# Attention and expert kernel: query operand by partition copies, and row maxima of tiles 5 to 7 from key differences

**Trace summary.** The page is one execution under the profiler, slowest core; times in us unless marked ns, Lnnn a source line. Parts: engine busy times, 40 slices in busy tenths (PEclk is TensorE's granted clock), DMA queues, the critical chain, the costliest instruction groups (busy, mean ns, idle before and its releaser), DMA issues.

```text
span 1182.0 us, 25214 instructions
## 1 busy us (share of the span) xinstructions
PE 1136.2 (96%) x8869; PEld 871.0 (74%) x8869; DVE 962.5 (81%) x1837; ACT 759.7 (64%) x1510; POOL 493.2 (42%) x377
## 2 busy tenths in 40 slices
PE   9989999999999899999989999999999999999997
PEld 4556666565566555655668899999999999999983
DVE  4789877867378998757678899999999999998877
ACT  4466555566655446556844677777777777777741
POOL 2223212112022121110110378777778777778740
PEclk9999999999999999999999999999999999999999
DMA  9580000000001000003030599999999999999988
GB/s 348 204 305 1 10 10 2 10 10 15 10 1 44 11 14 10 11 21 98 24 121 30 181 259 297 304 295 301 296 293 302 298 296 299 298 297 296 293 242 302
DMA packets 75516, 190.96 MB, mean 162 GB/s; under 512 B 11640, under 2 KB 12280, under 8 KB 75184
## 3 DMA queue, kind: packets, MB, share of 16 engines
q1 hardware_dynamic: 45200, 117.64, 29.5%
q0 software_dynamic: 28672, 71.32, 24.4%
q10 hardware_dynamic: 1568, 0.99, 0.3%
HBM read 137.41 MB, written 52.51 MB: 161 GB/s over the span
## 4 chain that ended last, share of the span: by engine, by line
PE 37%; POOL 20%; DVE 13%; issue 13%; DMA 8%; ACT 5%; DVEq 3%; POOLq 0%; ACTq 0%; SPq 0%
POOL acc_dram L779 13%; PE ps L1204 9%; DMA acc_dram<-y,slots 7%; POOL xg L764 7%; PE ps L1189 5%; PE ps L1236 4%; PE ps L1149 4%; PE ps L1111 4%; DVE nmax L1662 2%; PE ps L1174 2%; DVEq L1732 1%; DVE x_lo L1868 1%; PE ps L1221 1%; ACT probs L886 1%; PE ps L1287 1%
## 5 line engine op out<-in xcount | busy, mean ns | idle before, releaser
L779 POOL DMA_INDIRECT acc_dram<-y,slots x128 | 246.2, 1923 | 80.1 <-issue 53.5
L1662 DVE TENSOR_REDUCE nmax<-ps 128x1 f32<-128x512 f32 (+3 forms) x304 | 189.9, 656 | 59.4 <-PE ps L1149 29.8
L886 ACT ACTIVATE probs<-ps 128x512 f32<-128x512 f32 (+1 forms) x320 | 158.8, 555 | 74.1 <-PE ps L1189 72.0
L730 POOL TENSOR_SCALAR_AFFINE_SELECT probs<-probs 128x512 f32<-128x512 f32 x64 | 43.7, 685 | 293.1 <-ACT probs L886 293.1
L764 POOL DMA_INDIRECT xg<-h_dram,slots x128 | 130.6, 1020 | 84.1 <-issue 73.2
L1149 PE MATMUL ps<-kpad,qpT 128*128 128x512 f32 (+3 forms) x384 | 137.1, 429 | 9.5 <-ACT kpad L866 4.6
L1387 PE MATMUL ps<-x_hi,e_gu_hi 128*112 128x256 f32 (+1 forms) x768 | 120.2, 279 | 0.0
L1387 PE MATMUL ps<-x_hi,e_gu_lo 128*112 128x256 f32 (+1 forms) x768 | 119.6, 278 | 0.0
L1189 PE MATMUL ps<-qT,kT 98*128 98x512 f32 (+1 forms) x320 | 110.5, 424 | 4.0 <-ACT probs L886 3.1
L1387 PEld LDWEIGHTS ps<-x_hi,e_gu_hi 128*112 128x112 f32 (+1 forms) x768 | 105.7, 179 | 5.9
L1387 PE MATMUL ps<-x_lo,e_gu_hi 128*112 128x256 f32 (+1 forms) x768 | 109.9, 279 | 0.0
(11 more groups left out here) (237 smaller groups left out, 2392.3 us busy)
## 6 DMA issues: line engine op xcount, KB each, us to landing
e_gu<-in_gate_up SPq DMA_DIRECT2D x64, 704.0 KB, 7.4
e_d<-in_w_down SPq DMA_DIRECT2D x64, 224.0 KB, 4.7
acc_dram<-h SPq DMA_DIRECT2D x2, 4608.0 KB, 22.7
e_d<-in_w_down SPq DMA_DIRECT2D x64, 128.0 KB, 5.4
wmod_b<-in_wmod SPq DMA_DIRECT2D x2, 2048.0 KB, 18.9
xg<-h_dram SPq DMA_DIRECT2D x16, 256.0 KB, 6.5
acc_a<-acc_dram SPq DMA_DIRECT2D x8, 512.0 KB, 9.1
acc_b<-acc_dram SPq DMA_DIRECT2D x8, 512.0 KB, 6.6
```

Of the source, the lines that this page charges most:

```text
L779: pool.indirect_dma_start(out=acc_dram[a], out_offset=bass.IndirectOffsetOnAxis(ap=slots[:, at:at + 1], axis=0), in_=y[e % 2][:, h, :], in ...
L886: act.activation(probs[:, n % PROBS, 2 * pr:2 * pr + 2, off:CW], unit_bank(2 * n + pr)[:, :, off:CW], ACT.Exp).then_inc(s_exp, 1)
L1662: dve.tensor_reduce(nmax[:, 1 if lo else 0, first:first + heads], max_view(n, heads, hi - lo), AX.X, ALU.max, negate=True).then_inc(s_max, 1)
```

**Old kernel.**

- time, median of 3: 1183.49 us (1183.24 to 1183.9)
- span of the profiled execution: 1182.0 us
- TensorE (PE) busy: 1136.2 us, 96% of the span
- TensorE weight loads (PEld) busy: 871.0 us, 74%
- VectorE (DVE) busy: 962.5 us, 81%
- ScalarE (ACT) busy: 759.7 us, 64%
- GpSimd (POOL) busy: 493.2 us, 42%

**Task.**

```python
h = layernorm(x) * (1 + ca) + sa
q = (h @ Wq.T).reshape(B, S, H, hd).transpose(0, 2, 1, 3)
k = h @ Wk.T                      # one head, shared by all 16 query heads
v = h @ Wv.T
q, k = rmsnorm(rope(q), w_qn), rmsnorm(rope(k), w_kn)
scores = where(causal, einsum('bhqd,bkd->bhqk', q, k) * hd ** -0.5, lowest)
out = softmax(scores) @ v         # then rmsnorm over D and @ Wo.T
x = x + ga * out
h = layernorm(x) * (1 + cb) + sb
x = x + gb * (routed_experts(h, top 8 of 64) + shared_mlp(h))
```

**Patch.** The split of the queries into `qs`, the 16 transposes of a tile and the four copies out of their bank are gone. `qpT` (the high part, already there) and a new `qpT_lo` (bank less high part, one VectorE subtraction) are copied by DMA from partitions to partitions into `qT`: 12 copies a tile, issued by SyncE. The negated maxima, high and low, are turned by one transpose, copied by ScalarE and put into the last two rows of `qT` by two more DMAs. The order of the query heads in the weights changes to suit.

For tiles with i of 5 to 7, GpSimd writes differences of neighbouring key tiles. For each head TensorE fills one bank with q·(k_odd - k_even) and another with q·k_even; ScalarE takes the positive part of the first into `above`, and one VectorE instruction adds the second bank to it and reduces over the sum, since max(a, b) = b + positive(a - b). The clearing of the two sum buffers in DRAM moves from SyncE's queue at the start to ScalarE's at m = 24 and 36.

```diff
+            def query_rows(t):                    # SyncE
+                ...
+                for j in range(GH):
+                    heads, part = slice(NG * j, NG * j + NG), slice(HD * j, HD * j + HD)
+                    for r in range(2):
+                        sp.dma_start(dst[HD * r:HD * r + HD, heads, :], hi[part, :, :]).then_inc(s_rows_q[t % 2], 16)
+                sp.wait_ge(s_low, t + 1)
+                for j in range(GH):
+                    heads, part = slice(NG * j, NG * j + NG), slice(HD * j, HD * j + HD)
+                    sp.dma_start(dst[2 * HD:3 * HD, heads, :], lo[part, :, :]).then_inc(s_rows_q[t % 2], 16)
+            def maximum_rows(t):                  # SyncE
+                ...
+                sp.wait_ge(s_nT, t + 1)
+                for a in range(2):
+                    sp.dma_start(qT[q % 2][3 * HD + a:3 * HD + a + 1, t % CT, :, :].bitcast(f32), nmT[H * a:H * a + H, t % 2, :])\
+                      .then_inc(s_rows_q[t % 2], 16)
+            def difference(t):                    # GpSimd, once for every odd tile
+                ...
+                pool.tensor_tensor(dst, own.bitcast(f32), other.bitcast(f32), ALU.subtract).then_inc(s_kdiff, 1)
-            def stack_out(t, q4):                 # ScalarE, 4 a tile
-                act.activation(qT[q % 2][0:QK, GH * q4:GH * q4 + GH, at:at + P],
-                               ps[0:QK, stack_bank(t), :].rearrange("p (g t) -> p g t", t=P), ACT.Copy).then_inc(s_qT, 1)
+            def stack_out(t):                     # ScalarE, 1 a tile
+                act.activation(nmT[:, t % 2, :], ps[0:2 * H, stack_bank(t), 0:P], ACT.Copy).then_inc(s_nT, 1)
+            def positive(t, h):                   # ScalarE
+                act.wait_ge(s_mm, n + 1)
+                ...
+                act.activation(above[:, h % 2, 0:wide], max_view(n, 1, 512)[:, 0, 0:wide], ACT.Relu).then_inc(s_above, 1)
-            def second_high(t):                   # ScalarE
-                act.activation(qs[:, t % 2, :, HD:2 * HD].bitcast(f32r), t2[:, 0:H, :], ACT.Copy).then_inc(s_hi2, 1)
+            def row_max_paired(t, h):             # TensorE
+                pe.wait_ge(*freed(n - MAX_BANKS))
+                pe.matmul(bank[:, :, 0:2 * P], rows_q, kdiff[:, h % GH, :, :], start=True, stop=False)
+                last = pe.matmul(bank[:, :, 2 * P:pairs * P], rows_q, odd, start=False, stop=i % 2 == 0)
+                if i % 2:
+                    last = pe.matmul(bank[:, :, (pairs - 1) * P:pairs * P], ident_b[:, :], bias_b[:, :].unsqueeze(1), start=False, stop=True)
+                last.then_inc(s_mm, 1)
+                pe.wait_ge(*freed(n + 1 - MAX_BANKS))
+                last = pe.matmul(bank[:, :, 0:singles * P], rows_q, even, start=True, stop=i % 2 == 1)
+                if i % 2 == 0:
+                    last = pe.matmul(bank[:, :, (singles - 1) * P:singles * P], ident_b[:, :], bias_b[:, :].unsqueeze(1), start=False, stop=True)
+                last.then_inc(s_mm, 1)
-            def stack(t, q4):                     # TensorE, 4 groups of 4
-                for j in range(GH):
-                    last = pe.transpose(ps[0:QK, stack_bank(t), j * P:(j + 1) * P], qs[:, t % 2, GH * q4 + j, :], ident)
+            def stack(t):                         # TensorE, 1 a tile
+                pe.transpose(ps[0:2 * H, stack_bank(t), 0:P], nm[:, t % 2, :, :].rearrange("p a h -> p (a h)"), ident)\
+                  .then_inc(s_st, 1)
             def split(t, n):                      # VectorE
-                    dve.tensor_copy(q_parts[:, :, 0:HD].bitcast(f32r), t2[:, 0:H, :])
-                    dve.tensor_tensor(q_parts[:, :, 2 * HD:3 * HD].bitcast(f32r), t2[:, 0:H, :], q_parts[:, :, 0:HD],
-                                      ALU.subtract)
+            def row_max_paired(t, h):             # VectorE
+                dve.wait_ge(s_above, paired_before(t) + h + 1)
+                dve.wait_ge(s_mm, n + 2)
+                dve.tensor_tensor_reduce(above[:, h % 2, 0:wide], max_view(n + 1, 1, 512)[:, 0, 0:wide], above[:, h % 2, 0:wide], -1.0, 3e38,
+                                         ALU.add, ALU.min, nmax[:, 0, h:h + 1]).then_inc(s_max, 1)
+            def low(t):                           # VectorE
+                dve.tensor_tensor(qpT_lo[:, t % 2, :, :], ps[:, pack_bank(t), :].rearrange("p (g t) -> p g t", t=P),
+                                  qpT[:, t % 2, :, :].bitcast(f32), ALU.subtract).then_inc(s_low, 1)
             def scores(q, g, kt):                 # TensorE
                 if g == 0 and kt == 0:
-                    pe.wait_ge(s_qT, CT * (q + 1) * NG)
+                    for p in range(2):
+                        pe.wait_ge(s_rows_q[p], 16 * ROW_LOADS * (q + 1))
```

More of the change, by code:

```diff
@@ L130, in build_program @@
         pre.close()
-        qT = [sb(att, f"qT{p}", [P, H, CW], f32r) for p in range(2)]
+        qT = [sb(att, f"qT{p}", [P, CT, H, P], f32r) for p in range(2)]
         probs = sb(att, "probs", [P, PROBS, GH, CW])
@@ L279, in build_program @@
         (s_var, s_rstd, s_xn, s_xT, s_hT, s_q, s_qk, s_square, s_rope, s_ms, s_rr, s_parts, s_pack, s_packT, s_mm,
-         s_max, s_nmax, s_st, s_qT) = (sem("s_" + n) for n in (
+         s_max, s_nmax, s_st, s_nT) = (sem("s_" + n) for n in (
              "var", "rstd", "xn", "xT", "hT", "q", "qk", "square", "rope", "ms", "rr", "parts", "pack", "packT", "mm",
-             "max", "nmax", "st", "qT"))
+             "max", "nmax", "st", "nT"))
+        s_low, s_above, s_kdiff = (sem("s_" + n) for n in ("low", "above", "kdiff"))
+        s_rows_q = [sem(f"s_rows_q{p}") for p in range(2)]
         s_sc, s_exp, s_mask, s_pv, s_on, s_div = (sem("s_" + n) for n in ("sc", "exp", "mask", "pv", "on", "div"))
@@ L285, in build_program @@
         s_wo, s_scaled = sem("s_wo"), sem("s_scaled")
-        s_rec, s_t2, s_hi2 = (sem("s_" + n) for n in ("rec", "t2", "hi2"))
+        s_rec, s_t2 = (sem("s_" + n) for n in ("rec", "t2"))
         s_kv, s_kve, s_exr, s_posr = (sem("s_" + n) for n in ("kv", "kve", "exr", "posr"))
@@ L358, in pieces @@
             width = (i + 1) * P
+            if i >= PAIRED:
+                return 2 * H
             if width <= 512:
@@ L365, in pieces_before, with paired_before, freed @@
             return sum(pieces(k % TPB) for k in range(t))
+        def paired_before(t):
+            return sum(H for k in range(t) if k % TPB >= PAIRED)
+        def freed(n):
+            t = next(t for t in range(NT) if n < pieces_before(t + 1))
+            n -= pieces_before(t)
+            if t % TPB < PAIRED:
+                return s_max, pieces_before(t) - paired_before(t) + n + 1
+            if n % 2 == 0:
+                return s_above, paired_before(t) + n // 2 + 1
+            return s_max, pieces_before(t) - paired_before(t) + n // 2 + 1
         def pieces_at(i, h):
@@ L381, in max_view, with paired_due @@
             return bank[:, :, 0:width]
+        def paired_due(m):
+            t, h = divmod(m, H)
+            return [(t, h)] if 0 <= t < NT and t % TPB >= PAIRED else []
         def keys(q):
@@ L508, in build_program @@
                            "logits": 30, "out": 29}
-        STACK_IN_Z, STACK_STEP = 4, 1
+        STACK_IN_Z = 4
+        ROW_LOADS = 3 * GH + 2
+        QROWS_AT = 8, 0
+        QROWS_MOVED = (-9, -2, -10) + (0,) * 13
+        CLEAR_AT = 24, 36
+        ROWS_OUT_AT, CLEAR_ROWS_AT = 2, 30
         STACK_MOVED = (3, 2, 2, 1, -1, 0, 0, -1, -1, -1, 0, 1, 0, 0, 1, 1)
@@ L523, in stack_due @@
         def stack_due(m):
[L525 to L530, removed]
+            return [t for t in range(NT) if m == AT["stack"] + STACK_MOVED[t] + t * H]
         def stack_bank(t):
@@ L539, in due, with query_rows_due, differences_before @@
             return [(t, n) for t, n in found if 0 <= n < steps]
+        def query_rows_due(m):
+            return [t for t in range(NT) if m == t * H + QROWS_AT[t % CT] + QROWS_MOVED[t]]
+        def differences_before(t):
+            return sum(k % TPB % 2 for k in range(t))
         def chunk_due(m, part):
@@ L593, in _, with rows_out, clear_rows @@
             sp.dma_start(steps[:, :, :], numbers).then_inc(s_steps, 16)
[L595 to L605, removed]
+            def rows_out():
+                sp.wait_ge(s_rows, 1)
+                for n in range(4):
+                    sp.dma_start(rows_dram[:, n * D:(n + 1) * D], mod_rows[LANE * n:LANE * n + B, :]).then_inc(s_rows_out, 16)
+                sp.wait_ge(s_rows_out, 64)
+                sp.dma_start(mods[:, 0, 0, :], rows_dram[0, 0:D].unsqueeze(0).to_broadcast([P, D])).then_inc(s_gate, 16)
+                sp.dma_start(mods[:, 1:3, 0, :], rows_dram[0, D:3 * D].rearrange("(n d) -> n d", d=D).unsqueeze(0)
+                             .to_broadcast([P, 2, D])).then_inc(s_gates, 16)
+                sp.dma_start(mods[:, :, 1, :], rows_dram[1, 0:3 * D].rearrange("(n d) -> n d", d=D).unsqueeze(0)
```

(131 more changed lines are left out.)

91 lines of the change are left out of this document (46 added, 45 removed).

**Outcome.** New time over old: 1.0389, so slower.

| | before | after |
|---|---|---|
| time, median of 4 | 1183.61 us | 1229.68 us (1228.24 to 1232.44) |
| ratio after to before | | 1.0389, 95% interval 1.0374 to 1.0404 |
| span of the profiled execution | 1182.0 us | 1230.7 us |
| PE busy | 1136.2 us | 1140.5 us |
| DVE busy | 962.5 us | 917.8 us |

What follows compares the result with a forecast made beforehand. The prediction took TensorE as the limit for most stretches of the attention part. From 1183 us it took 37 net off TensorE's work and 8 of its waits, and added 5 for new links: about 1143 us, range 1118 to 1170.

Steps and rivals of the forecast that it cites:

- The new links: ScalarE between product and bank, small DMAs before each chunk's first score, clearing moved among the first copies: about 5 us added.
- The paired maxima of tiles 5 to 7: Six tiles' maxima: 384 matmuls for 272, 5 us allowed on TensorE; VectorE loses about 45 us, ScalarE gains 53 us.
- The return: In the attention part, relief of VectorE and changed ScalarE work should return perhaps 8 us of TensorE's waits.
- The cutting: Paired maxima in six tiles keep their columns but need 384 matmuls for 272; 5 us allowed for the extra ones.
- the forecast 45 us: VectorE's work in its six fullest tiles: one reduction per head goes, a two-operand one replaces the other; about 45 us less.
- Removing the transposes: TensorE, attention part: 256 transposes at 0.158 us go, 40 us, with about 4 us of waits; 16 return, 2.5 us.
- the 39.8 of 40 us: TensorE's busy time from 270 to 310 us, read as TensorE being the limit for most stretches of the attention part.
- The strongest way to the other side: ScalarE holds pairs' banks, TensorE stands 0.5 us for each of 96 heads, late copies as much; near 1190 us; slower 0.08.

**Why the prediction was wrong.**

The kernel was forecast at 1143 us and took 1229.68, slower than before instead of faster. The main cause is a stall at the start: the copies that bring the query operand across partitions go through SyncE's in-order list, and the two that the first score needs stood behind other copies while 9 MB of clearing filled the DMA engines. All compute engines stood from 80 to 90 us, TensorE 22.8 us in all. With the order of the list changed alone the kernel took 1210.51 us, with the clearing moved alone 1208.52 us, with both 1207.99 us. That is 22 of the 46 us. Another 15.5 us are the paired maxima of tiles 5 to 7, and 8 to 9 us are left with both gone, where the prediction had a gain of 37 us from the removed transposes.

- **The new links were to cost about 5 us in all (ScalarE between product and bank, small copies ahead of each first score, the clearing moved among the first copies).** This is the step that failed most. The prediction named the clearing and priced it without asking what stands in front of the waited-for copy in the issuing engine's list, nor what twelve copies cost at their issue: a median of 0.59 us each, 1.4 to 1.9 us for ten of the twelve while the clearing ran, and 0.6 us again where the clearing alone was moved. The Trainium skill, page "DMA: Bandwidth & Descriptors", section "Anatomy of one DMA — SWDGE (gpsimd) path", says that DMA engines do not wait on semaphores and that the wait is made by the issuing sequencer before dispatch; the trace agrees, since SyncE stood until 77.97 us for an earlier copy to land and nothing behind it could start. For the gpsimd path it states a fixed cost of about 2.0 us for one DMA; the copies here go out by SyncE, and land in a median of 2.0 us over the run as well.
- **The paired maxima of tiles 5 to 7 were to cost 5 us of TensorE for the cutting into more matmuls and to return 8 us of its waits, as VectorE loses 45 us of work.** The return is the term that failed. With the pairs taken out alone the kernel took 1216.12 us, 13.6 us less, and out of the kernel without the stall 15.5 us less (1207.99 to 1192.47). The cutting was sized about right: over the three tiles of the first batch TensorE is busy for 107.03 us with pairs and 105.59 us without, so some 3 us in both batches. VectorE's work fell by the forecast 45 us (962.5 to 917.8 us), but no wait came back: TensorE's idle time there rose from 5.5 to 8.8 us. VectorE now stands for ScalarE's positive part (22.5 us in those three tiles), and TensorE's next product with key differences waits for VectorE. The rest of the price goes with the clock: without the stall, the three tiles with pairs took 119.0 us at a granted clock of 0.97, with the same 8.8 us of idle time, against 111.1 us without pairs at 1.00.
- **Removing the transposes was to give TensorE 37 us.** This term was mis-sized, and its reading is the reason. 37.9 us for 240 transposes is the busy time of their group, and matmuls of one group overlap those of the next, so such times count more than TensorE's own: the 40 largest groups from 60 to 640 us sum to 746 us, while TensorE is busy for 551.9 us there. It is not true that busy time over count is what one instruction takes of this engine. Take all 256 transposes out of the trace of the kernel before, leave every other record where it is, and TensorE's busy time falls by 20.9 us, not 40. And less work was not less time. With stall and pairs out, TensorE is busy 12.0 us less than before (1124.2 against 1136.2 us) and idle 20.4 us more (66.2 against 45.8 us of the span). Put back into that kernel, 240 transposes cost 14.6 us (1192.47 to 1207.12), with TensorE busy for 17.3 us more and a better clock (0.992 against 0.986). So the 39.8 of 40 us that the prediction read as the limit did not mean that each microsecond of work was on the path; TensorE's work lies between waits for VectorE's reductions and ScalarE's copies, and what is taken out of it becomes, in part, a longer wait.
- **The rest.** With stall and pairs gone the query copies alone are still 8.4 us slower than before (1192.47 us, ratio 1.0077, 1.0054 to 1.0100), although they should have saved the transposes. The traces of the two kernels place a loss of that size in the first three tiles: the key transpose of tile 0 now waits for VectorE's subtraction of the low part, 3.9 us, and TensorE's clock is at its 1.2 GHz level behind the wait. The second row is the kernel before in that window, the first and third the kernel with the copies alone:

```profile
34.59 0.45 PE L1233 MATMUL ps<-con,ks 128*98 128x128 f32 x1 [3.91 <-DVE qpT_lo L1799]
```

```profile
34.00:40.00 6.00, 6.00 (x46) 3.27 (x39) 3.93 (x9) 0.86 (x3) 2.26 (x1) 1.00 0.74 278
```

```profile
34.00:40.00 6.00, 5.41 (x15) 2.63 (x15) 0.53 (x1) 2.04 (x6) 2.19 (x1) 0.50 1.06 342
```

  The copy of tile 2's keys starts 7.9 us later than before (68.56 against 60.70 us), and the lag is 8.4 us at the end of the attention part (619.74 against 611.25 us). In between it falls from 9.9 us at tile 6 to 6.3 us at tile 13, so some of the transposes' gain is there, and grows again to 10.6 us at tile 15, where the granted clock from 400 to 460 us is 0.94, 0.89, 1.00, 0.83, 1.00 and 0.83 by windows of 10 us and was 1.00 before. Over the span the clock is 0.986 against 0.996; by these figures the lower level lasts about 24 us longer, which costs up to 12 us of work (an estimate: half of it), more than the 8.4 us. The waits for the low part go on too (7.4 us in 60 to 640 us, against 1.5 us for the wait in the same place before). No run undid this wait or held the clock, so the cause of this part is argued from the traces, not shown.
- **The strongest way to the other side was to be ScalarE holding each pair's bank, 0.5 us for each of 96 heads, and as much for late copies, ending near 1190 us.** The two places were right, but the terms were not. Added up as stated, 48 and 48 us on 1143 us give 1239 us, not 1190. Measured, TensorE's matmuls wait 4.3 us in all for the positive part and 7.0 us for VectorE's sum behind it, and the late copies cost 22 us in one place, at the start, and not a little at each chunk. That 1239 us would have come near the measured 1229.68 us is luck.

In sum: 1183.6 + 21.7 (stall) + 15.5 (pairs) + 8.9 (the copies otherwise, net of the transposes; 8.4 against the kernel before timed beside it) = 1229.7 us. Each term is the difference of two runs, so they add up by their making; the first two are shown by runs, the third is what is left.

**What to carry to other kernels.**

Before moving work from a compute engine to DMA, write out the issuing engine's list in order and find, for the copy that a compute engine waits for first, everything in front of it: its waits, its number of issues (0.6 us each here, up to 1.9 us under load) and the bulk transfers that run at that moment. Price removed work on a full engine by putting it back or taking it out in a run, not by its busy time: here 14.6 us of 33.6 us counted. If only a trace is at hand, compare TensorE's busy time in all, since the busy times of its groups overlap. A cheaper form for one engine that puts a third engine between a product and its bank can give its gain back as waits.

**What the runs showed of the hardware.**

- Idle times of TensorE cost twice. In the kernel after, its granted clock stood at the lower of its two levels in the whole window from 80 to 100 us (0.50), at 0.70 from 70 to 80 us and at 0.51 from 34 to 40 us; over the span it is 0.964, against 0.978 with the stall removed and 0.986 with the pairs out as well. The first two score matmuls took 1.19 us behind the stall, at 98.54 us, and two of the same line took 0.71 us at 203.31 us in the kernel without it, where the clock was full.
- Matmuls of neighbouring groups overlap. A 256-wide product with key differences is 0.44 us long, and 48 of them make a group of 21.2 us, but the next matmul starts before it ends; a whole stretch with 17 us more in such groups had 1.4 us more of TensorE busy.
- Small copies from partitions to partitions (64 KB, in packets of 2 KB) land in a median of 2.0 us but occupy the issuing queue for 0.59 us each; beside bulk transfers such as the 4608 KB clearings they took up to 9.0 us to land and up to 1.9 us to issue.
- A weight load of 128 columns takes 0.19 us for fp32 operands and 0.10 us for bf16 ones here. The Trainium skill, page "TensorE: Matmul & The Clock Gate", section "LDWEIGHTS (loading the stationary operand)", gives columns / 1.2 in nanoseconds, by which 128 columns are an estimated 107 ns; the bf16 loads come near it, and for the fp32 ones the measurement decides. No run shows what the longer loads add to the time. Rows of the kernel in which the waited-for copies come first and the clearing later:

```profile
202.69 0.19 PEld L1268 LDWEIGHTS ps<-kdiff,qpT 128*128 128x128 f32 x1
...
203.27 0.10 PEld L1279 LDWEIGHTS ps<-bias_b,ident_b 128*128 128x128 bf16 x1
```
